# One graph network kernel: count matrices built one way and turned on load, run marks moved under other stages

## The chip, the cores and the metric

The kernel runs on one core of a Trainium2 chip. The metric is the device time of one execution in microseconds (us). The kernel before takes 4094.62 us (median of three runs, 4094.43 to 4096.85).

## What is computed

The reference is four graph layers one after another on 3,125 nodes with 64 features and 53,125 directed edges (25,000 random pairs both ways and one loop for each node), each layer behind a layer norm and a relu and added to its input:

```
h = max(layernorm(x), 0);  x = x + sage(sage1(h))       # two mean sums over the edges, into dst
h = max(layernorm(x), 0);  x = x + attend1(h, attr_32)  # softmax over the edges of each src
h = max(layernorm(x), 0);  x = x + gcn(h)               # one weighted sum over the edges, into src
h = max(layernorm(x), 0);  x = x + attend3(h, attr_2)   # softmax over the edges of each dst
```

Three of the sums over edges are plain ones: the first (`sage1`) and second (`sage2`) go from the source of an edge to its destination, the third (`gcn`) goes the other way round.

## The kernel before, in words

Nodes lie in 25 tiles of 128. The edges are sorted by pair of tiles (destination tile, source tile), so that a chunk of 128 edges has one source tile and one destination tile. For a plain sum each chunk becomes a count matrix of 128 x 128, of how many of its edges go from one node of the source tile to one of the destination tile; TensorE then multiplies the matrix with the rows of a tile, three times, since the rows are kept as three bf16 parts. There are 625 matrices for the first edges of each pair of tiles, whose tiles are known when the program is written (rows at fixed places), and 416 for the later ones, whose tiles are read from `pairs.offsets` at run time. An octet is eight such matrices; there are 131, and a quad (half an octet) is what one instruction makes. All engines are programmed by hand: each has its own order of instructions, with waits on semaphores, and stages stand one behind the other with a barrier between them.

The stages around the change, in order:

- `sort_dst` (`sort_and_multiply`): makes the matrices, uses them for the first sum and stores them in DRAM, and beside that sorts the edges by destination. For each of 261 quads VectorE compares the lanes of both ends with all 128 lanes (`hot`, L1208), TensorE multiplies the two one-hot halves to matrices (L1168), once for the way into `dst` and once for the way into `src`, ScalarE copies both from PSUM as bf16 (`held`, L1153), and SP stores both. The matrices into `dst` go on to `add_octet` (L1049 with tiles read at run time, L1052 with known ones). The sort (class `Placing`) goes in 52 groups of eight chunks: VectorE makes one-hot rows (`dve_hots`, L541 to L550), TensorE counts (`pe_before`, L515 and L518) and looks up (`pe_look`, L528 to L530), VectorE picks the slot (`dve_pick`, L571 to L580), and GpSimd scatters eight chunks of records (L686) as soon as the slot is there. A group begins at every second or third octet, a "slot" of the loop. On VectorE the whole of a group's work stands in front of the octet's two hots.
- `sort_src` (`sort_and_sum`): the second sum with the stored matrices into `dst`, loaded in four buffers (`HeldBlocks`, L1237), the sort by source, and the edge terms of the last layer. Here the rows of the later matrices are copied together by ScalarE beforehand (`LaterRows`, L1076), so that TensorE reads them at a fixed place.
- `mark_dst` and `mark_src` (`mark_runs`): for each sorted list, SP loads one word of each record (`lanes`, L926), TensorE spreads heads and ends of the columns, VectorE works out in 24 steps where runs of equal lanes begin and end, and SP stores two tables of rows for the attention passes.
- `start1`, `tables1`, `store1`: the layer norm, a matrix product, and the store of `keys_values`; then the first attention (`attend1`, which reads the marks of `src`).
- `gcn_sum` (`sum_blocks`): the third sum, with the stored matrices into `src`. Then the last attention (`attend3`, which reads the marks of `dst`).

Of the kernel before, what the change touches and what calls it, by code (L numbers as in the profile page):

```python
# [17 lines left out]
ALU = mybir.AluOpType  # L18
# [885 lines left out]
def mark_runs(nc, name, k, r, record, width):  # L904


    with ExitStack() as ctx:
        at = Stage(nc, ctx, name)
        lanes = at.sb("lanes", [P, CA])
        same, lone, part = at.sb("same", [P, CA]), at.sb("lone", [P, CA]), at.sb("part", [P, CA])  # L910
        heads_ps, ends_ps, tiles_ps, node_ps = at.ps("heads_ps", [P, 512]), at.ps("ends_ps", [P, 512]), at.ps("tiles_ps", [P, 512]), at.ps("node_ps", [P, 512])
        turn_ps = at.ps("turn_ps", [P, 4, P])
        turned, turned16, far = at.sb("turned", [P, 4, P]), at.sb("turned16", [P, 4, P], BF16), at.sb("far", [P, 4, P + 1])
        loaded, spread, stepped, cleared = at.gather_sem("loaded"), at.sem("spread"), at.sem("stepped"), at.sem("cleared")
        lanes_turned, rows_made, stored = at.sem("lanes_turned"), at.sem("rows_made"), at.sem("stored")
        blocks = [(0, 3, P), (3, 4, CA - 3 * P)]
        block = at.block()
        every = record.rearrange("(p c) w -> p c w", p=P)[:, :, 1].bitcast(F32)
        quarter = CA // 4

        @block.sync
        def _(sp):
            with nc.allow_non_contiguous_dma(reason="one word of each record"):
                for q in range(4):
                    part_of = slice(q * quarter, (q + 1) * quarter)
                    sp.dma_start(lanes[:, part_of], every[:, part_of]).then_inc(loaded, 16)  # L926
            sp.wait_ge(rows_made, 4)
            for low, high, n in blocks:
                chunks = slice(low * P, low * P + (high - low) * n)
                by_block = lambda ap: ap.rearrange("(q c) f -> c q f", c=n)  # L930
                sp.dma_start(by_block(r.lane_rows[chunks, :]), turned16[0:n, low:high, :]).then_inc(stored, 16)
                for h in range(r.heads):
                    sp.dma_start(by_block(r.far_rows[chunks, h * (P + 1):(h + 1) * (P + 1)]), far[0:n, low:high, :]).then_inc(stored, 16)
            sp.wait_ge(stored, 2 * 16 * (1 + r.heads))
# [1594 lines left out]
```

## Time and profile before

| | |
|---|---|
| median of three runs | 4094.62 us |
| the profiled execution's own time | 4094.71 us |
| its span, first to last instruction | 4092.8 us |
| TensorE busy (matmul; weight load) | 2633.9 us; 2222.5 us |
| VectorE, ScalarE, GpSimd busy | 2367.9, 1032.5, 2190.6 us |
| mean granted TensorE clock | 0.578 |
| bytes moved | 420.01 MB |

No engine is busy for more than two thirds of the span, since the stages have different limits: a stage has to be read by itself, by its own window and its own waits. The profiled execution stands 0.09 us above the median; 1.9 us lie outside its span.

### The profile page before, as it was taken

The numbers are of one execution on the slowest core, as the hardware profiler recorded it, in microseconds if no ns is written. First come the engines' busy times: TensorE is split into PE (matmuls) and PEld (weight loads), VectorE is DVE, ScalarE is ACT, GpSimd is POOL, SyncE is SP. The second block draws the span as 40 slices with busy tenths as digits, with TensorE's granted clock in tenths as the row PEclk, the third lists the DMA queues.
The fourth block names the chain that finished last, engine by engine and source line by source line (L and its number), as shares of the span: only waits on it lengthen the run. The fifth ranks groups of instructions, "written<-read, shape, count | busy, mean of one in ns | idle before, by whom it ended". The sixth has DMA issues, their size and how long they took to land. (4 is left out here: it accounts for less than half of the span.)

```text
span 4092.8 us, 97260 instructions
## 1 busy us (share of the span) xinstructions
PE 2633.9 (64%) x33372; PEld 2222.5 (54%) x33373; DVE 2367.9 (58%) x5708; ACT 1032.5 (25%) x2929; POOL 2190.6 (54%) x2408
## 2 busy tenths in 40 slices
PE   4666664677777766888881256666645745666663
PEld 3455552666666655778770145555544644555553
DVE  7777776665666644665641466666542035666664
ACT  1222221333333323444430011111125611111110
POOL 1777772455555542777770077777600007777770
PEclk6555555667666666666565655555557965555555
DMA  2422220444444433666658244444404603333340
GB/s 69 138 77 68 72 65 14 138 134 144 143 138 141 144 98 94 184 178 180 177 150 11 31 103 98 101 99 101 72 1 148 190 18 103 96 95 97 98 87 9
DMA packets 453000, 420.01 MB, mean 103 GB/s; under 512 B 267719, under 2 KB 313420, under 8 KB 452704
## 3 DMA queue, kind: packets, MB, share of 16 engines
q1 hardware_dynamic: 374922, 339.92, 30.9%
q0 software_dynamic: 68096, 66.33, 7.7%
q10 hardware_dynamic: 9686, 9.60, 0.7%
q8 instruction: 211, 3.46, 0.4%
q14 instruction: 85, 0.70, 0.1%
HBM read 309.26 MB, written 106.34 MB: 102 GB/s over the span
## 5 line engine op out<-in xcount | busy, mean ns | idle before, releaser
L1628 POOL DMA_INDIRECT attend_pass_rows<-mix_values,attend_pass_rec x440 | 448.6, 1019 | 143.3 <-issue 142.0
L1628 POOL DMA_INDIRECT attend_pass_rows<-keys_values,attend_pass_rec x440 | 448.4, 1019 | 130.7 <-issue 126.1
L686 POOL DMA_INDIRECT by_dst<-dst_edges_rec,dst_edges_slot x416 | 431.1, 1036 | 140.0 <-issue 139.1
L686 POOL DMA_INDIRECT by_pair<-pair_edges_rec,pair_edges_slot x416 | 400.7, 963 | 132.6 <-issue 132.3
L686 POOL DMA_INDIRECT by_src<-src_edges_rec,src_edges_slot x416 | 402.3, 967 | 128.6 <-issue 127.7
L1643 PE MATMUL attend_pass_bank<-attend_queries,attend_pass_turned 128*128 x2640 | 348.1, 234 | 8.1 <-issue 5.8
L1619 POOL MEMSET attend_pass_gate<- 128x2 f32 x2 | 0.2, 100 | 603.1 <-POOLq L111 603.1
L1643 PEld LDWEIGHTS attend_pass_bank<-attend_queries,attend_pass_turned 128*128 128x128 bf16 x2640 | 275.1, 104 | 69.9 <-issue 10.6
L1649 PE MATMUL attend_pass_bank<-all_ident,attend_pass_logits 128*32 128x128 f32 (+1 forms) x110 | 42.5, 386 | 383.9 <-DVE attend_pass_logits L1891 202.7
L1153 ACT CAST sort_dst_held_dst<-sort_dst_made_dst 128x512 bf16<-128x512 f32 x261 | 152.4, 584 | 508.2 <-PE sort_dst_made_dst L1168 508.1
L1208 DVE TENSOR_TENSOR sort_dst_hot<-all_firsts,all_lane_quads 128x1024 bf16<-128x1024 bf16 x157 | 109.1, 695 | 289.9 <-PE sort_dst_made_src L1168 289.9
L1649 PEld LDWEIGHTS attend_pass_bank<-all_ident,attend_pass_logits 128*32 128x32 f32 (+1 forms) x110 | 10.5, 95 | 398.4 <-issue 190.5
L1049 PE MATMUL sage_acc<-all_parts,sort_dst_held_dst 128*128 x1248 | 174.0, 226 | 77.4 <-issue 76.2
L1662 PE MATMUL attend_acc<-attend_pass_sent,attend_pass_inner 128*128 128x68 bf16 (+1 forms) x2640 | 167.1, 246 | 71.0 <-DVE attend_pass_sent L1712 71.0
L1662 PEld LDWEIGHTS attend_acc<-attend_pass_sent,attend_pass_inner 128*128 128x128 bf16 x2640 | 149.5, 132 | 102.3 <-issue 102.3
L1049 PEld LDWEIGHTS sage_acc<-all_parts,sort_dst_held_dst 128*128 128x128 bf16 x1248 | 127.7, 102 | 131.7 <-issue 94.2
L1168 PE MATMUL sort_dst_made_dst<-sort_dst_hot 128*128 128x128 bf16 x1041 | 165.3, 294 | 23.7 <-ACT sort_dst_held_dst L1153 23.7
L1776 ACT ACTIVATE attend_pass_whole<-attend_pass_shifted 128x32 f32<-128x32 f32 (+1 forms) x110 | 26.9, 244 | 594.7 <-DVE attend_pass_shifted L1741 594.7
L550 DVE SCALAR_TENSOR_TENSOR sort_pairs_same<-sort_pairs_key_rows,sort_pairs_keys,sort_pairs_fixed 128x128 bf16<-128x128 f32 x416 | 112.1, 343 | 102.6 <-ACT sort_pairs_keys L499 102.6
L1670 PE MATMUL attend_pass_runs_bank<-attend_pass_ends,attend_pass_sent 128*68 128x2 bf16 (+1 forms) x2640 | 171.4, 197 | 0.0
L1168 PE MATMUL sort_dst_made_src<-sort_dst_hot 128*128 128x128 bf16 x1041 | 169.3, 297 | 0.1
L1670 PEld LDWEIGHTS attend_pass_runs_bank<-attend_pass_ends,attend_pass_sent 128*68 128x68 bf16 (+1 forms) x2640 | 162.1, 165 | 5.5
(643 smaller groups left out, 7051.9 us busy)
## 6 DMA issues: line engine op xcount, KB each, us to landing
blocks_into_dst<-sort_dst_held_dst SPq DMA_DIRECT2D x130, 256.0 KB, 2.1
blocks_into_src<-sort_dst_held_src SPq DMA_DIRECT2D x130, 256.0 KB
sort_src_held<-blocks_into_dst SPq DMA_DIRECT2D x130, 256.0 KB
gcn_sum_held<-blocks_into_src SPq DMA_DIRECT2D x130, 256.0 KB, 3.1
sort_pairs_key_rows<-pair_edges_key_rows SPq DMA_DIRECT2D x52, 512.0 KB
sort_dst_key_rows<-dst_edges_key_rows SPq DMA_DIRECT2D x52, 512.0 KB
sort_src_key_rows<-src_edges_key_rows SPq DMA_DIRECT2D x52, 512.0 KB
edge_terms<-sort_src_terms SPq DMA_DIRECT2D x110, 128.0 KB
```

Of the source, the lines that this page charges most:

```text
L550: last = nc.vector.scalar_tensor_tensor(self.same[b][:, u, :], self.key_rows[b][:, u * P:(u + 1) * P], self.keys[b][:, u:u + 1], self.earlier,
L686: nc.gpsimd.indirect_dma_start(out=out, out_offset=bass.IndirectOffsetOnAxis(ap=e.place[:, c:c + 1], axis=0), in_=e.rec[:, c, :], in_offse ...
L1049: last = nc.tensor.matmul(sums[:, bass.ds(to[j], D)], block[:, j, :], of, start=False, stop=True, skip_group_check=True)
L1153: nc.scalar.copy(held[c][b][:, low:high, :], made_ps[c][:, 0:high - low, :]).then_inc(kept[c], 1)
L1168: last = nc.tensor.matmul(made_ps[c][:, j, :], hot[i % 2][:, 1 - c, :, j], hot[i % 2][:, c, :, j], start=True, stop=True)
L1208: nc.vector.tensor_tensor(hot[i % 2][:], places[:, :, t:t + QUAD].unsqueeze(2).to_broadcast([P, 2, P, QUAD]), k.lane_quads[:].unsqueeze(1) ...
L1628: nc.gpsimd.indirect_dma_start(out=w.rows[b][:, u, :], out_offset=None, in_=table, in_offset=bass.IndirectOffsetOnAxis(ap=rec[b][:, u, 0:1 ...
L1643: last = nc.tensor.matmul(front.asked(u), turned[b][:, u, :], queries[:, j, bass.ds(to[u], front.asks)], start=(j == 0), stop=(j == 2))
L1649: nc.tensor.transpose(logits_ps, w.logits[:], k.ident[:]).then_inc(logits_turned, 1)
L1662: last = nc.tensor.matmul(flat(acc[:])[:, bass.ds(to[u], W)], inner[b][:, u, :], sent[b][:, j, u, :], start=False, stop=True, skip_group_c ...
L1670: last = nc.tensor.matmul(runs_ps[:, u, :], sent[b][:, j, u, :], ends[b][:, u, :], start=(j == 0), stop=(j == 2))
L1776: nc.scalar.activation(w.weight, shifted[:].unsqueeze(2), ACT.Exp).then_inc(w.raised, 1)
```

## The change

Four things are changed, and a fifth follows from them.

1. `sort_dst` makes each matrix one way only, source lanes against destination lanes, and stores one table. One set of PSUM banks for two ways becomes two banks in turn for one (`made_ps[i % 2]`), and `hot` gets four buffers for two.
2. `gcn_sum` loads the same table with transposing loads, which turn each 128 x 128 matrix on the way in.
3. The rows of later matrices are copied together by ScalarE (`LaterRows`) in `sort_dst` too, and `pe_before` of the next group stands one octet later in TensorE's order.
4. The marks of `dst` leave their stage: their lanes are loaded in four parts in `sort_src`, and the rest is done in `gcn_sum` by SP, TensorE and VectorE. The lanes of `src` are loaded by SP at the start of `start1`, and the stage `mark_src` now comes behind `tables1` and takes the store of `keys_values` with it.

```
 def add_octet(nc, pairs, parts, acc, block, o, into, rows, between=None):
     if later:
-        to, frm = (...values_load... engines=[PE] ... for c in (into, 1 - into))
+        _, to = nc.values_load_multi_w_load_instructions(pairs.offsets[0:1, into, first:first + U], engines=[mybir.EngineType.PE], ...)
...
+        if later:
+            out, of = sums[:, bass.ds(to[j], D)], rows[:, j, :, :]
 # sort_and_multiply
-        hot = at.sb2("hot", [P, 2, P, QUAD], BF16)
-        made_ps = [at.ps(f"made_{n}", [P, QUAD, P]) for n in ("src", "dst")]
+        hot = [at.sb(f"hot{b}", [P, 2, P, QUAD], BF16) for b in range(HOTS)]
+        made_ps = at.ps2("made", [P, QUAD, P])
+        later = LaterRows(at, nc, pairs, parts, DST)
 # its SP
-                for c in each_end:
-                    sp.wait_ge(kept[c], quads_before(o + 1))
-                    sp.dma_start(by_end[c][o][:, 0:n * P], flat(held[c][o % 3][:, 0:n, :])).then_inc(...)
+                sp.wait_ge(kept, quads_before(o + 1))
+                sp.dma_start(by_octet[o][:, 0:n * P], flat(held[b][:, 0:n, :])).then_inc(stored[b], 16)
 # its ScalarE
+                if later.ahead(o) is not None:
+                    later.act(act, later.ahead(o), summed)
...
-                    for c in each_end:
-                        act.wait_ge(made[c], i + 1)
-                        nc.scalar.copy(held[c][b][:, low:high, :], made_ps[c][:, 0:high - low, :]).then_inc(kept[c], 1)
+                    act.wait_ge(made, i + 1)
+                    nc.scalar.copy(held[b][:, low:high, :], made_ps[i % 2][:, 0:high - low, :]).then_inc(kept, 1)
 # its TensorE
-                for c in each_end:
-                    if i > 0:
-                        pe.wait_ge(kept[c], i)
-                    for j in range(n):
-                        last = nc.tensor.matmul(made_ps[c][:, j, :], hot[i % 2][:, 1 - c, :, j], hot[i % 2][:, c, :, j], ...)
+                if i > 1:
+                    pe.wait_ge(kept, i - 1)
+                for j in range(n):
+                    last = nc.tensor.matmul(made_ps[i % 2][:, j, :], hot[i % HOTS][:, SRC, :, j], hot[i % HOTS][:, DST, :, j], ...)
...
                 if o in slots:
-                    g = slots[o]
-                    placing.pe_look(pe, g, g % 2)
-                    if g + 1 < G:
-                        placing.pe_before(pe, g + 1, (g + 1) % 2)
+                    placing.pe_look(pe, slots[o], slots[o] % 2)
+                if o - 1 in slots and slots[o - 1] + 1 < G:
+                    placing.pe_before(pe, slots[o - 1] + 1, (slots[o - 1] + 1) % 2)
 # its VectorE
-                    if i > 1:
-                        dve.wait_ge(made[SRC], i - 1)
+                    if i >= HOTS:
+                        dve.wait_ge(made, i - HOTS + 1)
 # HeldBlocks.sp_load
+        if self.turned:
+            sp.dma_start_transpose(self.held[b][:, 0:n, :], self.blocks[o][:, 0:n * P]).then_inc(self.loaded[b], 16)
 # sort_and_sum, SP
                 held.sp(sp, o)
+                if o % (OCTETS // 4) == OCTETS // 8:
+                    marks.load_part(sp, o // (OCTETS // 4))
 # sum_blocks (gcn_sum)
+        held = HeldBlocks(at, nc, pairs, parts, into, blocks, turned=True)
...
                 held.sp(sp, o)
+                if o == OCTETS // 2:
+                    marks.sp(sp)
+            marks.sp_end(sp)
...
+                if o == OCTETS // 8:
+                    marks.pe(pe)
                 held.pe(pe, pairs, parts, acc, o, into)
+
+        @block.vector
+        def _(dve):
+            marks.dve(dve)
 # build
-        mark_runs(nc, "mark_dst", k, into, by_dst, 4)
-        mark_runs(nc, "mark_src", k, outof, by_src, 34)
...
+        def load_lanes(sp):
+            for q in range(4):
+                marks[1].load_part(sp, q)
+        node_stage(nc, "start1", k, start1, roots=1, before=load_lanes)
         linear(nc, "tables1", k, wide, c.tables1, 196, c.tables1_bias, tall)
-        node_stage(nc, "store1", k, lambda o: None, [(by_tile(keys_values), tall[:, :, 0:P])])
+        mark_runs(nc, "mark_src", marks[1], [(by_tile(keys_values), tall[:, :, 0:P])])
```

`RunMarks` holds the body of the old `mark_runs`, cut by engine into `load_part`, `sp`, `pe` and `dve`, with the same instructions.

TensorE around a slot of `sort_dst`, before (`look` and `before` are the sort's two steps, `made` the matrices, `sage_acc` the first sum):

```order
L530 MATMUL sort_dst_look_ps<-all_ones,sort_dst_same 128x25
L515 MATMUL sort_dst_before_ps<-sort_dst_tiles,sort_dst_lanes 128x25 x28
L518 MATMUL sort_dst_before_ps<-sort_dst_tiles,sort_dst_lanes 128x25 x8
L1168 MATMUL sort_dst_made_dst<-sort_dst_hot 128x128 x4
L1168 MATMUL sort_dst_made_src<-sort_dst_hot 128x128 x4
L1052 MATMUL sage_acc<-all_parts,sort_dst_held_dst 128x64 x24
```

The same place now:

```order
L530 MATMUL sort_dst_look_ps<-all_ones,sort_dst_same 128x25
L1192 MATMUL sort_dst_made<-sort_dst_hot 128x128 x4
L1078 MATMUL sage_acc<-all_parts,sort_dst_held 128x64 x24
L1192 MATMUL sort_dst_made<-sort_dst_hot 128x128 x4
L515 MATMUL sort_dst_before_ps<-sort_dst_tiles,sort_dst_lanes 128x25 x28
L518 MATMUL sort_dst_before_ps<-sort_dst_tiles,sort_dst_lanes 128x25 x8
```

Two quads and the sum of the octet before now stand between the look and the next group's counting, and each quad has four matmuls for eight.

SP in `sort_src` at the first of the four parts of the lanes (octets 16, 48, 80 and 112), now:

```order
L1265 DMA sort_src_held<-blocks 128x1024
L1454 DMA edge_terms<-sort_src_terms 128x256
L1265 DMA sort_src_held<-blocks 128x1024
L916 DMA all_run_lanes_dst<-by_dst 128x110x1
L1454 DMA edge_terms<-sort_src_terms 128x256
L480 DMA sort_src_lane_rows<-src_edges_lane_rows 128x1024
L476 DMA sort_src_key_rows<-src_edges_key_rows 128x1024
```

Only the row of `all_run_lanes_dst` is new here; behind it on the same queue stand the rows that VectorE needs for the group after the next.

SP in `gcn_sum`, now (before, these were 131 loads L1237 of `gcn_sum_held<-blocks_into_src` and nothing else):

```order
L1263 DMA_TRANSPOSE gcn_sum_held<-blocks 128x8x128 x70
L932 DMA lane_rows_dst<-gcn_sum_turned 128x3x128
L934 DMA far_rows_dst<-gcn_sum_far 128x3x129 x2
L932 DMA lane_rows_dst<-gcn_sum_turned 56x128
L934 DMA far_rows_dst<-gcn_sum_far 56x129 x2
L1263 DMA_TRANSPOSE gcn_sum_held<-blocks 128x8x128 x59
```

All loads are transposing ones, and six stores of the marks stand between the loads.

## Rows read from the trace of the kernel before

**Rows 1.** Windows: stretch, length, busy us (instructions) of PE, PEld, DVE, ACT, POOL, PEclk, DMA, GB/s
```profile
711.00:1528.00 817.00, 620.32 (x8335) 536.25 (x8335) 488.90 (x1353) 284.86 (x574) 441.19 (x469) 0.65 0.43 136
2228.00:2294.00 66.00, 7.71 (x26) 4.43 (x26) 16.58 (x33) 0.00 (x0) 0.00 (x0) 0.53 0.89 19
3100.00:3267.00 167.00, 124.68 (x3127) 111.97 (x3127) 0.50 (x1) 109.94 (x416) 0.00 (x0) 0.95 0.69 207
```
**Rows 2.** Waits of `sort_dst`: who waited for whom, us in total, times, longest
```profile
DVE sort_dst_hot L1208 <- PE sort_dst_made_src L1168: 291.2, 157, 5.7
POOL sort_dst_gate L1219 <- DVE dst_edges_slot L580: 227.5, 48, 20.4
PE sort_dst_before_ps L515 <- DVE sort_dst_same L550: 83.0, 28, 5.1
```
**Rows 3.** Timeline of POOL in `sort_dst`: the first gate, the last scatter
```profile
731.71 0.21 POOL L1219 TENSOR_TENSOR sort_dst_gate<-sort_dst_gate 128x1 f32<-128x1 f32 x1 [20.44 <-DVE dst_edges_slot L580]
...
1519.02 0.96 POOL L686 DMA_INDIRECT by_dst<-dst_edges_rec,dst_edges_slot  x1 [0.30 <-issue]
```
**Rows 4.** Timeline of DVE in `sort_dst`: one group's work, then two hots
```profile
810.53 0.36 DVE L571 TENSOR_TENSOR sort_dst_picked<-sort_dst_look_ps,sort_dst_tiles 128x200 f32<-128x200 f32 x1
...
816.71 1.29 DVE L1208 TENSOR_TENSOR sort_dst_hot<-all_laters,all_lane_quads 128x1024 bf16<-128x1024 bf16 x2
```
**Rows 5.** Page, part 5: groups of instructions, busy us, mean ns, idle before
```profile
L686 POOL DMA_INDIRECT by_dst<-dst_edges_rec,dst_edges_slot x416 | 431.1, 1036 | 140.0 <-issue 139.1
L686 POOL DMA_INDIRECT by_src<-src_edges_rec,src_edges_slot x416 | 402.3, 967 | 128.6 <-issue 127.7
L1049 PE MATMUL sage_acc<-all_parts,sort_dst_held_dst 128*128 x1248 | 174.0, 226 | 77.4 <-issue 76.2
L1168 PE MATMUL sort_dst_made_src<-sort_dst_hot 128*128 128x128 bf16 x1041 | 169.3, 297 | 0.1
```
**Rows 6.** Waits of `sort_src`, columns as in Rows 2
```profile
PE sort_src_before_ps L515 <- DVE sort_src_same L550: 66.6, 25, 6.7
POOL sort_src_gate L1351 <- DVE src_edges_slot L580: 24.0, 6, 17.9
```
**Rows 7.** Tile `mark_dst_lanes`: SP's issue in ns, min/median/max; time to landing
```profile
L926 SPq DMA_DIRECT2D mark_dst_lanes<-by_dst x4: 390/7728/8231, 2164.4 to 2180.4; - x4
...
DMA to landing us min/median/max: 10.5/18.5/19.3
```
**Rows 8.** Timeline from `mark_dst` to the first attention
```profile
2164.43 24.22 SPq L926 DMA_DIRECT2D mark_dst_lanes<-by_dst  x4
...
2228.25 24.21 SPq L926 DMA_DIRECT2D mark_src_lanes<-by_src  x4
...
2262.98 1.84 PE L940 MATMUL mark_src_heads_ps<-mark_src_lanes,all_top_row 128*128 128x440 f32 x2 [32.89 <-DMA mark_src_lanes<-by_src]
...
2294.26 1.82 DVE L2419 TENSOR_TENSOR all_x<-all_x,all_wide 128x1600 f32<-128x1600 f32 x1 [9.32 <-PEq L111]
...
2306.66 1.82 DVE L1541 TENSOR_SCALAR all_wide<-start_centred 128x1600 f32<-128x1600 f32 x1
2309.93 0.72 ACT L1513 COPY tables_held<-all_wide 128x640 f32 x1 [5.67 <-PEq L1492]
...
2332.65 0.39 SPq L2235 DMA_DIRECT2D keys_values<-all_tall  x1
2340.69 1.64 DVE L2040 CAST attend_queries<-all_tall 128x1428 bf16<-128x1428 f32 x1 [8.95 <-PEq L111]
```
**Rows 9.** Tile `gcn_sum_held`: SP's issue in ns, first and last start; landing
```profile
L1237 SPq DMA_DIRECT2D gcn_sum_held<-blocks_into_src x131: 319/320/1498, 3100.6 to 3260.8; - x131
...
DMA to landing us min/median/max: 2.5/3.1/4.7
```
**Rows 10.** Timeline: the last scatter's successor in `sort_dst`, and the end of `gcn_sum`
```profile
1529.48 1.82 DVE L1476 TENSOR_TENSOR all_wide<-sage_acc,all_scale 128x1600 f32<-128x1600 f32 x1 [23.31 <-PEq L111]
...
3266.50 1.82 DVE L1476 TENSOR_TENSOR all_wide<-gcn_acc,all_scale 128x1600 f32<-128x1600 f32 x1 [166.94 <-PEq L111]
```

More of the change, by code:

```diff
@@ L907, in mark_runs @@
+def mark_runs(nc, name, marks, stores):
     with ExitStack() as ctx:
         at = Stage(nc, ctx, name)
[L909 to L913, printed above, removed]
@@ L922, in _ @@
         def _(sp):
[L923 to L933, printed above, removed]
@@ L1045, in add_octet @@
             between()
-        for part in range(3):
-            if later:
-                of = parts[:, part, :, :].rearrange("p t f -> p (t f)")[:, bass.ds(frm[j], D)] if rows is None else rows[:, j, part, :]
-                last = nc.tensor.matmul(sums[:, bass.ds(to[j], D)], block[:, j, :], of, start=False, stop=True, skip_group_check=True)
-            else:
-                ends = divmod(first + j, NT)[::-1]
-                last = nc.tensor.matmul(sums[:, ends[into] * D:(ends[into] + 1) * D], block[:, j, :], parts[:, part, ends[1 - into], :],
-                                        start=False, stop=True, skip_group_check=True)
+        if later:
+            out, of = sums[:, bass.ds(to[j], D)], rows[:, j, :, :]
+        else:
+            ends = divmod(first + j, NT)[::-1]
+            out, of = sums[:, ends[into] * D:(ends[into] + 1) * D], parts[:, :, ends[1 - into], :]
+        for part in range(3):
+            last = nc.tensor.matmul(out, block[:, j, :], of[:, part, :], start=False, stop=True, skip_group_check=True)
     return last
@@ L1258, in pe, with sort_and_sum @@
         pe.wait_ge(self.loaded[b], 16 * (o // self.COPIES + 1))
-        add_octet(self.nc, pairs, parts, acc, self.held[b], o, into, between, self.later.pe(pe, o)).then_inc(self.used, 1)
-def sort_and_sum(nc, name, k, e, r, out, filled, fills, pairs, parts, acc, blocks, into, terms):
+        add_octet(self.nc, pairs, parts, acc, self.held[b], o, into, self.later.pe(pe, o), between).then_inc(self.used, 1)
+def sort_and_sum(nc, name, k, e, r, out, filled, fills, pairs, parts, acc, blocks, into, terms, marks):
     with ExitStack() as ctx:
@@ L2451, in build @@
             acc = sums_of(sums, "gcn")
-            sum_blocks(nc, "gcn_sum", k, pairs, parts, acc, blocks[SRC], SRC)
+            sum_blocks(nc, "gcn_sum", k, pairs, parts, acc, blocks, SRC, marks[0])
             scale_sums(nc, "gcn_scale", acc, scale, summed)
```

220 lines of the change are left out of this document (127 added, 93 removed).

## The prediction

> **What bounds the kernel now.** No engine is busy throughout, so I read stage by stage: first the windows of the stages that the change touches, then in each the waits, then single instructions in the timeline.
>
> `sort_dst` takes 817 us, and every engine has slack there: TensorE is busy for 620, VectorE for 489, GpSimd for 441 [rows 1]. The waits say how that comes about. VectorE waits 291.2 us for TensorE before a hot (it has two buffers), TensorE waits 83.0 us in 28 pieces for VectorE's `same` rows before it can count the next group, and GpSimd waits 227.5 us for slots [rows 2]. So the two work in turns: VectorE does a group's sort while TensorE has no hots left, then TensorE catches up while VectorE waits. From the first gate at 731.7 to the last scatter at 1519.0 a group takes 787.3 / 52 = 15.1 us [rows 3]. The stage ends 9.5 us after the last scatter's end (1529.48 less 1519.98) [rows 3, 10].
>
> What GpSimd needs without waiting is the floor. Its 416 scatters into `by_dst` are busy for 431.1 us and have 140.0 us of issue between them; with 0.2 us for a gate that is (431.1 + 140.0) / 52 + 0.2 = 11.2 us a group. The same scatters in `sort_src`, mostly queued without a wait, make (402.3 + 128.6) / 52 + 0.2 = 10.4 [rows 3, 5].
>
> The marks are a different matter: `mark_dst` from 2164.4 to 2228.3 and `mark_src` after it are mostly a wait for four loads of single words. Each takes SP some 7.7 us, together 24.2; the last is there about 35 us after the first was issued, and TensorE idles 32.9 [rows 7, 8]. `gcn_sum` (3100.6 to 3266.5, 165.9 us) runs TensorE at a granted clock of 0.95, the higher level, and takes 1.27 us an octet; each load is there 2.5 to 4.7 us after its issue, and there are four buffers [rows 1, 9, 10].
>
> **`sort_dst`: one way only.** Out go 1,041 matmuls with 169.3 us of TensorE [rows 5], 261 copies on ScalarE and 131 stores on SP. TensorE keeps at most 620.3 - 169.3 = 451 us, 8.7 a group [rows 1, 5]. For the 416 later matrices the source tile is no longer read by TensorE: their sum now has 174.0 us of matmuls and 77.4 us of idle time for register work [rows 5], and part of both goes; I count it at nothing, since TensorE isn't the floor. ScalarE takes over 416 row copies; `gcn_sum` has the same number and is busy with them for 109.9 us [rows 1], less than what it loses here, so it stays far below the stage's length.
>
> VectorE's work does not shrink. A group is 6.2 us from its first pick to the next hot (810.53 to 816.71) and has five hots of 0.6 us (two in 1.29) [rows 4], so 9.2 us; by busy time it is 488.9 / 52 = 9.4 [rows 1]. What shrinks are its waits. With four hot buffers it can be two octets ahead, and `pe_before` one octet later finds `same` done, since TensorE first does two quads and a sum (the order around the slot shows it). The turn left is that VectorE's base of the next group needs this counting: two quads, a sum and the counting after the group's first hot, which by these rows ends near VectorE's next slot. I allow 0.5 us for it and get about 9.9 us a group, under GpSimd's 10.4 to 11.2. So **GpSimd becomes the bound**. I take 10.8, the middle: a queue in front of it removes the wait at each gate, but the same number of hots runs beside the same scatters, which is where they are longer than in `sort_src` (1,036 ns against 967) [rows 5]. The last scatter then ends at 731.7 + 52 x 10.8 = 1293.3, and the stage at 1302.8 for 1529.5: **-227 us**. At 10.4 it would be -247, at 11.2 -206.
>
> **`mark_dst` goes:** from its first load to the next stage's, **-63.8 us** in full [rows 8]. Three things pay for it.
> - `sort_src`: four loads on SP between those of the sum. The next transfer on SP then waits some 8 us (7.7 to 8.2 us held, 10.5 to landing) [rows 7]. TensorE already waits 66.6 us in 25 pieces for rows that hang on this queue, and GpSimd waits for slots only 24.0, 17.9 of it at the start, so the two run nearly level [rows 6]. What delays a group's rows by 8 us is paid in full where the next slot is two octets on: nothing at best, 4 x 8.2 = 33 at worst. Behind octet 112 a slot follows at 113 and the next at 115 (8 us), behind 16 one at 17 but the next only at 20 (half); behind 48 and 80 the rows come an octet or two later. I take **+12**.
> - `gcn_sum`, TensorE: one pass of the marks is 7.7 us of TensorE [rows 1]; six stores delay SP's loads by some 3. VectorE has nothing else there (0.5 us busy) [rows 1] and ScalarE's row copies don't wait for it. While TensorE does marks, the four buffers fill, so about half comes back: **+5**, between 0 and 11.
>
> **`mark_src`, `start1`, `store1`.** From 2228.25 to 2340.69 now 112.4 us [rows 8]. Later: `start1` lasts as long as SP's issue of the loads, 24.2, since the layer norm is shorter (2294.26 to 2308.48), with 1.45 to the next stage: 25.7. Then `tables1`, 22.7, under which the loads land; then the marks from where the lanes are there, 31.3 (2262.98 to 2294.26), and some 2 for the first matmul and the memsets, which the wait hid. `store1` (8.0) runs under the marks. Sum 81.7: **-30.7 us**.
>
> **The transposing loads** are the unknown: the trace of before has none. Below: nothing, if they land like the 131 plain loads of the same bytes (3.1 us). Nearest row: these same loads [rows 9]. I take one more transfer on top of the landing. At the stage's 207 GB/s [rows 1] an octet's 262,144 bytes are 1.27 us, so 4.37 us to landing. Load o + 4 is issued when octet o is used and must be there three octets later: 4.37 / 3 = 1.46 us an octet, 191 for 166: **+25 us**. Above: the rivals below. The Trainium skill ("DMA: Bandwidth & Descriptors", "Latency and other measured facts") gives transposing transfers 261 GB/s with scattered middle dims; an octet would then be an estimated 1.0 us, below TensorE's pace, and the sum 25 us lower. No run so far shows it.
>
> **Sum**, on the profiled execution's 4094.7 us, 0.1 above the median: 4094.7 - 226.7 - 63.8 - 30.7 + 12 + 5 + 25 = **3815.5**, say 3816.
>
> **The rivals.**
> - *The two engines go on in turns* (17%). If a group costs VectorE its 9.4 us and a wait as long as TensorE's of today (83.0 / 28 = 3.0 us) [rows 2], a group is 12.4 us; `sort_dst` ends at 1386, -143.5, and the kernel takes 3899. For it: the base still hangs on TensorE's counting. Against: two more buffers and the moved counting are aimed at just the two waits that are longest.
> - *Transposing loads at half the stage's rate* (10%): 2.53 us an octet, and the loads become the pace of `gcn_sum`, 332 us instead of 191: 3957. For it: the loads already land hardly in time (TensorE's clock is 0.95, it has no reserve of time to hide under).
> - *Slower than before* (4%): the eight 128 x 128 blocks of a load go one behind the other, each with its own trip. With the shortest landing of today, 2.5 us [rows 9], a load is 20 us, `gcn_sum` 2,620 us and the kernel some 6,250. It decides from 304 / 131 = 2.3 us more than 1.27, that is 3.6 us a load or 0.45 a block, where all other terms (-304) are used up. Against it: one instruction replaces one instruction, and all 16 queues can share its blocks. The Trainium skill ("VectorE: DVE Perf Modes", "The three transpose paths") states 1309 ns for one 128 x 128 block by DMA; eight in turn would be an estimated 10.5 us a load and the kernel near 5,000. No row here bears on it, and a single block's time holds a landing that eight can share.
> - *More than forecast* (5%): GpSimd at 10.4 and loads that land as now, 3766.
>
> **How the numbers follow.** The forecast has 63%. The range of 3770 to 3900 takes in the bounds of GpSimd's pace (+/-20), SP's four parts (-12, +21), loads up to 1.9 us an octet, and the first rival; about 18% are left out, most of it above. A measurement of this kernel tells about 0.2%, 8 us, from no change. Faster by more than that: 0.95; the same: 0.01, which only loads near 3.6 us an octet would give; slower: 0.04.
>
> **What would show it.** Right: the gate in `sort_dst` waits far less than 227.5 us and scatters follow one another every 10.4 to 11.2 us a group; TensorE's wait for `same` is nearly gone; no stage stands between `sort_src` and `start1`; `start1` lasts about 26 us; `gcn_sum` takes 185 to 210 us, with TensorE waiting for loads. Wrong: a VectorE that still waits over 100 us for matrices, `gcn_sum` over 250 us, or a `sort_src` longer by over 35.

## The result and the profile after

The changed kernel takes 3947.86 us (median of four runs, 3941.8 to 3952.96), beside 4095.74 before: a ratio of 0.9632 with a 95% interval of 0.9608 to 0.9656. It is faster by 148 us; 279 were forecast, and the time lies outside the range of 3770 to 3900. The profiled execution took 3952.96 us, the longest of the four, with a span of 3951.2.

Where the 141.6 us between the two spans came from, stage by stage (each from a row of the timeline to the same row after):

| stretch | before | after | difference | forecast |
|---|---|---|---|---|
| `sort_dst` up to its sum's scaling (since the program's start) | 1529.48 | 1383.60 | -145.9 | -226.7 |
| the two products behind it | 56.3 | 58.0 | +1.7 | 0 |
| `sort_src` up to its scaling | 576.3 | 613.9 | +37.6 | +12 |
| from there to `attend1`, marks included | 178.7 | 83.3 | -95.4 | -94.5 |
| `attend1` and what follows, up to `gcn_sum` | 759.9 | 759.2 | -0.7 | 0 |
| `gcn_sum` | 165.9 | 229.9 | +64.0 | +30 |
| the rest | 826.3 | 823.4 | -2.9 | 0 |

The removed stages came out to within a microsecond. Three terms were mis-sized, all the same way, by 81, 26 and 34 us, some 140 together.

**`sort_dst`.** The page's part 5 has the scatters of the changed kernel (they answer to [rows 5]):

```profile
L686 POOL DMA_INDIRECT by_dst<-dst_edges_rec,dst_edges_slot x416 | 499.2, 1200 | 123.3 <-issue 123.3
...
L686 POOL DMA_INDIRECT by_src<-src_edges_rec,src_edges_slot x416 | 402.3, 967 | 133.8 <-issue 132.6
```

The scatters into `by_dst` had taken 1,036 ns; they now take 1,200, while those into `by_src`, in the stage where there are no hots, are what they were. The waits of the stage, columns as in [rows 2]:

```profile
PE sort_dst_made L1192 <- DVE sort_dst_hot L1232: 127.3, 51, 3.6
...
POOL sort_dst_gate L1243 <- DVE dst_edges_slot L580: 18.5, 1, 18.5
...
PE sort_dst_before_ps L515 <- DVE sort_dst_same L550: 5.1, 1, 5.1
...
DVE sort_dst_hot L1232 <- PE sort_dst_made L1192: 0.7, 2, 0.4
```

VectorE's 291.2 us of waiting before hots are gone (0.7 are left), TensorE's wait for `same` fell from 83.0 us to one wait of 5.1, and GpSimd waits for a slot once, at the start (the gate is an addition of one element that stands in front of each group's scatters). So the turns were broken and GpSimd became the bound, as forecast; but it takes (1364.2 - 730.5) / 51 = 12.4 us a group, not 10.8. The windows of the stage (columns as in [rows 1]) show that it could do better:

```profile
900.00:1000.00 100.00, 74.24 (x1491) 68.32 (x1488) 96.39 (x274) 53.55 (x144) 80.64 (x69) 0.76 0.51 154
...
1200.00:1300.00 100.00, 12.80 (x247) 11.38 (x244) 9.07 (x25) 5.88 (x11) 76.97 (x85) 0.55 0.06 15
```

While VectorE works (96% busy) GpSimd gets through 69 instructions in 100 us; once VectorE is done, about 1,210, through 85. The timeline shows who holds it:

```profile
1009.88 0.95 POOL L686 DMA_INDIRECT by_dst<-dst_edges_rec,dst_edges_slot  x1 [0.30 <-issue]
...
1010.51 1.28 DVE L1232 TENSOR_TENSOR sort_dst_hot<-all_laters,all_lane_quads 128x1024 bf16<-128x1024 bf16 x2
...
1010.85 2.80 POOL L1243 TENSOR_TENSOR sort_dst_gate<-sort_dst_gate 128x1 f32<-128x1 f32 x1
...
1011.72 2.62 DVE L1232 TENSOR_TENSOR sort_dst_hot<-all_firsts,all_lane_quads 128x1024 bf16<-128x1024 bf16 x4
```

Six hots stand in a chain, and a gate, else 0.2 us, lasts 2.80. It ends at 1013.65; in the unmerged rows the first five hots follow one another without a gap until 1013.60, and the sixth begins at 1013.65. Over all 416 scatters of the stage, held against the rows of the hots: 322 that overlap no hot take 0.97 us on average, some 64 that overlap hots by over half a microsecond take 2.5. In the kernel before, the hots stood singly (157 times) or in pairs (52); here they stand in chains of four (25) and six (26).

**`sort_src`.** Its waits, and SP's timeline at the first of the four parts of the lanes:

```profile
PE sort_src_before_ps L515 <- DVE sort_src_same L550: 81.5, 26, 11.3
DVE sort_src_turned L546 <- DMA sort_src_lane_rows<-src_edges_lane_rows: 74.2, 29, 10.2
...
POOL sort_src_gate L1382 <- DVE src_edges_slot L580: 56.4, 19, 18.9
```

```profile
1532.25 0.44 SPq L916 DMA_DIRECT2D all_run_lanes_dst<-by_dst  x1
1532.73 9.76 SPq L1454 DMA_DIRECT2D edge_terms<-sort_src_terms  x1
1542.58 0.38 SPq L480 DMA_DIRECT2D sort_src_lane_rows<-src_edges_lane_rows  x1
```

The load itself is issued in 0.44 us, the transfer behind it holds SP for 9.76, and the lane rows come 10 us late. Gate by gate, set against the kernel before, GpSimd falls back by 6, 7, 3 and 7 us at the four places, and by some 15 more in between; what the 15 hang on is not shown.

**`gcn_sum`.** The tile of the loads (columns as in [rows 9]) and a window in the middle of the stage:

```profile
L1263 SPq DMA_TRANSPOSE gcn_sum_held<-blocks x131: 1230/1307/2797, 2897.9 to 3120.3; - x131
...
DMA to landing us min/median/max: 3.1/4.3/5.8
```

```profile
3000.00:3040.00 40.00, 23.76 (x552) 22.22 (x552) 0.00 (x0) 18.90 (x72) 0.00 (x0) 0.83 1.00 163
```

A load lands 4.3 us after its issue, for 4.37 forecast; but an octet takes (229.9 - 4.6) / 131 = 1.72 us (4.6 us pass before the first matmul). Each load holds SP for 1.31 us (median), where a plain one held it for 0.32 [rows 9]. The DMA share is 1.00 at 163 GB/s in this window, where plain loads moved 207 at a share of 0.69 [rows 1]. TensorE's granted clock over the stage is 0.80, for 0.95 before; how much of the 64 us that carries is not shown.

### The profile page after: what moved, and what is told of

It is laid out like the page before. It is cut to its first block and busy times, and to the rows that moved or that the text cites. A ratio compares the mean times of both kernels' runs of the same rounds, so it can differ in the third digit from the quotient of the medians.

```text
span 3951.2 us, 94649 instructions
## 1 busy us (share of the span) xinstructions
PE 2387.3 (60%) x32326; PEld 2036.0 (52%) x32332; DVE 2354.8 (60%) x5708; ACT 1014.1 (26%) x3084; POOL 2267.6 (57%) x2408
## 5 line engine op out<-in xcount | busy, mean ns | idle before, releaser
L686 POOL DMA_INDIRECT by_dst<-dst_edges_rec,dst_edges_slot x416 | 499.2, 1200 | 123.3 <-issue 123.3
L1192 PE MATMUL sort_dst_made<-sort_dst_hot 128*128 128x128 bf16 x1041 | 160.7, 295 | 127.3 <-DVE sort_dst_hot L1232 127.3
L1690 PEld LDWEIGHTS attend_pass_bank<-all_ident,attend_pass_logits 128*32 128x32 f32 (+1 forms) x110 | 10.5, 95 | 398.0 <-issue 188.7
L1178 ACT CAST sort_dst_held<-sort_dst_made 128x512 bf16<-128x512 f32 x261 | 151.2, 584 | 226.9 <-PE sort_dst_made L1192 224.2
L1192 PEld LDWEIGHTS sort_dst_made<-sort_dst_hot 128*128 128x128 bf16 x1041 | 98.9, 121 | 133.0 <-DVE sort_dst_hot L1232 132.6
L1799 ACT CAST attend_pass_sent<-attend_pass_rest 128x544 bf16<-128x544 f32 (+1 forms) x110 | 70.2, 638 | 362.8 <-DVE attend_pass_rest L1749 362.8
L1101 ACT COPY gcn_sum_later_rows<-all_parts 128x192 bf16 x416 | 109.9, 347 | 123.3 <-PE gcn_acc L1078 104.5
L550 DVE SCALAR_TENSOR_TENSOR sort_src_same<-sort_src_key_rows,sort_src_keys,sort_src_before_ps 128x128 bf16<-128x128 f32 x416 | 112.0, 341 | 37.2 <-DMA sort_src_key_rows<-src_edges_key_rows 37.1
```

The source lines that it names most:

```text
L550: last = nc.vector.scalar_tensor_tensor(self.same[b][:, u, :], self.key_rows[b][:, u * P:(u + 1) * P], self.keys[b][:, u:u + 1], self.earlier,
L686: nc.gpsimd.indirect_dma_start(out=out, out_offset=bass.IndirectOffsetOnAxis(ap=e.place[:, c:c + 1], axis=0), in_=e.rec[:, c, :], in_offse ...
L1101: last = self.nc.scalar.copy(self.rows[n % self.COPIES][:, j, :, :], self.source[:, :, bass.ds(at[j], D)])
L1178: nc.scalar.copy(held[b][:, low:high, :], made_ps[i % 2][:, 0:high - low, :]).then_inc(kept, 1)
L1192: last = nc.tensor.matmul(made_ps[i % 2][:, j, :], hot[i % HOTS][:, SRC, :, j], hot[i % HOTS][:, DST, :, j], start=True, stop=True)
L1690: nc.tensor.transpose(logits_ps, w.logits[:], k.ident[:]).then_inc(logits_turned, 1)
```

## The experiments

All start from the changed kernel, and each is compared with it stage by stage, in one profiled execution; for the last four there are medians of four runs, the others ran once. Stages that an edit doesn't touch show what such a comparison can tell: `sort_dst` ended between 1383.2 and 1385.1 us in the five executions that leave it alone, `gcn_sum` took 228 to 235 us in six.

### sort_dst: what lengthens the scatters

**spread**: the hots of the octets up to the next slot are issued one at a time between the steps of the sort: behind the base, and in `dve_hots` behind the lanes and twice among the eight `same`.

```
             placing.dve_base(dve, g, g % 2)
+            one_hot()
             if g + 1 < G:
-                placing.dve_hots(dve, g + 1, (g + 1) % 2, (g + 1) // 2)
+                placing.dve_hots(dve, g + 1, (g + 1) % 2, (g + 1) // 2, one_hot)
+            while quads:
+                one_hot()
```

> One change to the changed kernel: in sort_dst VectorE issues the hots of the octets up to the next slot one at a time between the steps of the group's sort (after the base, after the lane rows, inside the eight same rows), where they stood in chains of two to six behind it. Same instructions, same work. Theory C (chains): GpSimd is held while hots run back to back, since 64 scatters that overlap hots by over half a us take 2.48 us on average in the changed kernel and the 322 that overlap none take 0.97; then the scatters' mean falls from 1,200 to 1,000 to 1,050 ns, a group takes 10.4 to 11.0 us, and the stage ends 70 to 100 us earlier (its mean's multiplication at 1,285 to 1,315 for 1,383.6). Rival T (traffic): scatters are longer because more bytes move in a shorter stage; then the mean stays at 1,150 to 1,250 ns, and the stage ends within 15 us of 1,383.6.

The kernel took 3882.1 us. The stage ended at 1324.7, 58.9 us earlier, and GpSimd took 11.25 us a group:

```profile
L689 POOL DMA_INDIRECT by_dst<-dst_edges_rec,dst_edges_slot x416 | 441.7, 1062 | 124.3 <-issue 124.2 <-DVE dst_edges_slot L583 0.2
```

The same instructions in another order take the scatters from 1,200 to 1,062 ns (1,050 at most were expected), while the stage moves as many bytes a second as before this edit (157 GB/s between 900 and 1,000, for 154). Traffic is out. The stage ended 10 us after what theory C expected, and this piece of its timeline shows why, and what it is in a hot that holds GpSimd:

```profile
1003.26 0.96 POOL L689 DMA_INDIRECT by_dst<-dst_edges_rec,dst_edges_slot  x1 [0.30 <-issue]
...
1003.36 1.21 DVE L543 TENSOR_TENSOR sort_dst_lanes<-dst_edges_lane,sort_dst_before_ps 128x1024 bf16<-128x1024 bf16 x1
...
1004.50 0.68 DVE L1226 TENSOR_TENSOR sort_dst_hot<-all_laters,all_lane_quads 128x1024 bf16<-128x1024 bf16 x1
...
1004.52 1.48 POOL L689 DMA_INDIRECT by_dst<-dst_edges_rec,dst_edges_slot  x1 [0.30 <-issue]
```

A single hot can still cost the scatter beside it half a microsecond (1.48 for 0.96). The comparison of lanes (L543), as large and longer, costs its neighbour nothing: its second input lies in PSUM, where a hot has both in SBUF. The contrast is one between two instructions, not one edit.

**hot_f32**: the table of lanes in float32.

```
-    k.lane_quads[:].unsqueeze(1).to_broadcast([P, 2, P, QUAD]), ALU.is_equal).then_inc(hots, 1)
+    k.lane_quads32[:].unsqueeze(1).to_broadcast([P, 2, P, QUAD]), ALU.is_equal).then_inc(hots, 1)
```

> One change to the changed kernel: the table of lanes that a hot compares with is kept in float32 for bf16, so that a hot (128x1024) takes longer, by the other comparisons of this size some 1.2 us for 0.64. Same results. Theory F (the fast two-byte form holds GpSimd): scatters fall to 960 to 1,000 ns, and VectorE, at 9.7 + 5 x 0.58 = 12.6 us a group, becomes the bound; the stage ends between 1,380 and 1,420. Theory S (a comparison with both inputs in SBUF holds GpSimd, whatever its form): the chains hold twice as long, the scatters' mean rises to 1,350 to 1,600 ns. Rival T (traffic): scatters stay near 1,200 ns or fall a little with the slower stage, to 1,100 at least.

4130.2 us; the stage ended at 1552.7. Hots take 1,213 ns, as long as L543, and the scatters 1,627:

```profile
L687 POOL DMA_INDIRECT by_dst<-dst_edges_rec,dst_edges_slot x416 | 677.0, 1627 | 122.0 <-issue 122.0
```

```profile
998.37 2.35 DVE L1233 TENSOR_TENSOR sort_dst_hot<-all_laters,all_lane_quads 128x1024 bf16<-128x1024 bf16 x2
998.62 7.48 POOL L687 DMA_INDIRECT by_dst<-dst_edges_rec,dst_edges_slot  x1 [0.30 <-issue]
...
1000.64 4.62 DVE L1233 TENSOR_TENSOR sort_dst_hot<-all_firsts,all_lane_quads 128x1024 bf16<-128x1024 bf16 x4
...
1006.40 0.96 POOL L687 DMA_INDIRECT by_dst<-dst_edges_rec,dst_edges_slot  x1 [0.30 <-issue]
```

Theory S holds, with a mean 27 ns above its range, and F falls: a scatter that begins beside the first hot of a chain of six ends 0.84 us behind the last, after 7.48 us. So the slow form holds GpSimd too, for as long as the chain lasts. Here a hot is as long as L543 and differs from it in where its second input lies; 48 scatters of this run that overlap L543 (now L544) and the small comparison before it, and nothing else of VectorE, take 0.96 us on average. A hot that reads its lanes from PSUM was not tried.

**hots2** and **before_early** take back one edit each.

```
-    HOTS, HELD = 4, 3
+    HOTS, HELD = 2, 3
```

> One change to the changed kernel: sort_dst has two hot buffers for four, as before the change. Theory N (buffers broke the turns): VectorE waits for TensorE before hots again, over 100 us in sum, a group takes 13 to 15 us and the stage ends at 1,410 to 1,520. Rival O (one-way matrices and the moved counting did): VectorE stays under 10.5 us a group; then, as chains of hots are at most two or so long, theory C makes GpSimd faster, the scatters' mean falls to 1,030 to 1,120 ns and the stage ends at 1,310 to 1,360 for 1,383.6.

3903.8 us: with two buffers the kernel is 44 us *faster*. VectorE waits for TensorE again, but only for 100.3 us, and by these waits the hots stand apart:

```profile
L686 POOL DMA_INDIRECT by_dst<-dst_edges_rec,dst_edges_slot x416 | 443.6, 1066 | 129.8 <-issue 129.8
```

```profile
DVE sort_dst_hot L1232 <- PE sort_dst_made L1192: 100.3, 104, 1.3
```

The stage ended at 1339.3, in the range that rival O and theory C give together. Rival O's condition did not hold, though: VectorE's last hot ends at 1314.6, that is 11.3 us a group and not under 10.5, and GpSimd waits for slots again, 34.7 us in 17 pieces for 18.5 in one. VectorE and GpSimd run nearly level here, and the gain is that of the shorter scatters. The buffers that were to relieve VectorE made the chains.

```
             placing.pe_look(pe, slots[o], slots[o] % 2)
-        if o - 1 in slots and slots[o - 1] + 1 < G:
-            placing.pe_before(pe, slots[o - 1] + 1, (slots[o - 1] + 1) % 2)
+            if slots[o] + 1 < G:
+                placing.pe_before(pe, slots[o] + 1, (slots[o] + 1) % 2)
```

> One change to the changed kernel: TensorE's counting of the next group (pe_before) stands right behind the look again, as before the change. Theory G (GpSimd bounds the stage with time to spare on the others): TensorE waits for the same rows again, some 100 us, and VectorE a little, but the stage ends within 15 us of 1,383.6. Rival O (the moved counting is what broke the turns): VectorE takes over 12.4 us a group, GpSimd waits for slots again (over 50 us), and the stage ends after 1,400.

3965.9 us; the stage ended at 1396.4, 12.8 us later, with 79.3 us of TensorE's wait back and GpSimd still never waiting after its first slot. Theory G: the moved counting is worth little here. So each of these two edits can go alone without the turns coming back in full, and both_2buf below shows the same of the second way. The rows at fixed places were not tried alone, so which of the edits broke the turns stays open.

### sort_src: the lanes

**lanes_sage** issues the four loads in the two products ahead of the stage, two in each.

```
 # sort_src, SP
-    if o % (OCTETS // 4) == OCTETS // 8:
-        marks.load_part(sp, o // (OCTETS // 4))
 # build
+    linear(nc, "sage1", ..., before=lambda sp: [marks[0].load_part(sp, q) for q in (0, 1)])
+    linear(nc, "sage2", ..., before=lambda sp: [marks[0].load_part(sp, q) for q in (2, 3)])
```

> One change to the changed kernel: the four loads of the lanes of dst are issued in the two matrix products between sort_dst and sort_src (two in each, where SP has nothing to do and by_dst is finished), not in sort_src. Theory Q (queue): each of the four holds up the rows behind it on SP's queue, and GpSimd and TensorE, which run level, never make it up; then sort_src goes back from 613.9 us (1,441.6 to 2,055.5) to 572 to 582, GpSimd's wait for slots from 56.4 to about 24 us, and the products' stages grow by 3 us at most; kernel 3,905 to 3,915. Rival R (rewritten sum): sort_src is longer because the sum's instructions or its one table changed; then it stays at 600 to 615.

3919.6 us. `sort_src` took 582.4 us (1439.13 to 2021.53), GpSimd's wait for slots was 26.3 us, near the 24.0 of the kernel before, and the products took 54.4. Theory Q: by this pair of executions the four loads were worth 31.5 of the 37.6 us. From the scaling of `sort_dst` to that of `sort_src`, the eight executions that keep the four loads there take 660 to 673 us, the five that move them 635 to 642, and the kernel before took 632.5. So the loads are worth some 29 us, and the 5 that are left for the rewritten sum are within the scatter. SP's row in the two products, where nothing waits for it:

```profile
1387.45 29.41 SPq L916 DMA_DIRECT2D all_run_lanes_dst<-by_dst  x4
```

### gcn_sum: rate, instructions or landing

**gcn_halves**, **gcn_8bufs** and **gcn_plain**:

```
 # gcn_halves
-    sp.dma_start_transpose(self.held[b][:, 0:n, :], self.blocks[o][:, 0:n * P])
+    for low in range(0, n, QUAD):
+        sp.dma_start_transpose(self.held[b][:, low:high, :], self.blocks[o][:, low * P:high * P])
 # gcn_8bufs
-    HeldBlocks(at, nc, pairs, parts, into, blocks, turned=True)
+    HeldBlocks(at, nc, pairs, parts, into, blocks, turned=True, copies=8)
 # gcn_plain
+    HeldBlocks(at, nc, pairs, parts, into, blocks, turned=False)
```

> One change to the changed kernel: each transposing load of gcn_sum is issued as two, of four matrices each. Same bytes, same results. Theory B (the transposing transfers run at their own rate, 159 GB/s in the changed kernel, that is 1.65 us for 262,144 bytes): an octet still takes 1.65 us and gcn_sum 225 to 240 us. Rival I (each transposing instruction holds SP's queue for its 1.3 us): two are 2.6 us or more an octet, gcn_sum 340 us or more.

4085.3 us; `gcn_sum` took 371.2.

```profile
L1265 SPq DMA_TRANSPOSE gcn_sum_held<-blocks x261: 1189/1267/2517, 2891.3 to 3256.2; - x131
```

```profile
3000.00:3040.00 40.00, 21.46 (x360) 19.23 (x360) 0.00 (x0) 12.15 (x48) 0.00 (x0) 0.53 0.48 97
```

Half the bytes hold SP as long (1,267 ns), and the DMA share is 0.48: here rival I decides. So each transposing instruction takes SP 1.2 to 1.3 us at least, and some take up to 2.5.

> One change to the changed kernel: gcn_sum holds eight buffers of matrices for four. Same results. Theory B (rate): still 1.65 us an octet, gcn_sum 222 to 232 us for 229.9. Rival L (landing; the prediction's own mechanism, a load that lands 4.3 us after its issue with four buffers): with eight the landing is covered, and gcn_sum falls to 170 to 180 us.

3926.7 us; `gcn_sum` took 210.8, between the two theories (a window of the stage, then the tile of its loads):

```profile
3000.00:3040.00 40.00, 25.77 (x576) 23.73 (x576) 0.00 (x0) 21.20 (x80) 0.00 (x0) 0.84 1.00 178
```

```profile
L1263 SPq DMA_TRANSPOSE gcn_sum_held<-blocks x131: 1231/1308/3026, 2889.9 to 3092.7; - x131
...
DMA to landing us min/median/max: 3.4/4.3/6.0
```

Four buffers cost 19 us. With eight the loads run at 166 to 178 GB/s, 1.57 us an octet over the whole stage, and what sets this pace can be read from the trace: no buffer does, since a load is issued some 6 us after its buffer came free (0.8 us at the least, where TensorE does the marks). SP does: it begins an issue 0.04 us after the last (median), and the 131 issues take 195 of the 205 us from the first to the end of the last, 1.49 each on average (median 1.31; every fifth or so takes 1.6 to 3.0). A load still lands 4.3 us after its issue, and when one is issued no more than three others are under way. With four buffers a load was issued 0.6 us on average after its buffer came free, up to 2.5 (4.3 behind the stores of the marks); in the kernel before it was 0.05. So theory B's rate of the transfers is not needed to explain the pace, and it is not shown; whether the transfers lengthen some of SP's issues stays open.

> One change to the changed kernel: gcn_sum loads the matrices plainly, so the third sum goes the wrong way round; all else as it was, the marks in this stage too. Theory B (rate of the transposing transfers): gcn_sum falls from 229.9 to 168 to 176 us, that is the 165.9 of before and the marks' 5 or so, SP's issue to 0.32 us each and the landing to 3.1. Rival M (marks): the marks' matmuls and six stores carry a good part of the 64 us; then 185 us or more stay.

3901.8 us; `gcn_sum` took 183.1, between the theories again. With four buffers turning costs 229.9 - 183.1 = 46.8 us, which leaves 17.2 for the marks with their stores: while TensorE does them (octets 16 to 19) the stage falls behind by some 6 us; the other 11 are spread over later octets, and what they hang on is not shown.

### Versions made of the findings

**best_a** joins spread hots (six places for four), the lanes of `dst` in the products, half of the lanes of `src` in `tables1`, and eight buffers in `gcn_sum`; **best_b** adds a second table for every second octet:

```
+BOTH = [o for o in range(OCTETS) if o % 2 == 0]
+    ways(o): (DST, SRC) if o in BOTH else (DST,)
 # HeldBlocks
-    if self.turned:
+    if self.turned and o not in BOTH:
         sp.dma_start_transpose(...)
```

> Four edits to the changed kernel together, same results: hots one at a time in six places of the group's sort (spread had four places and left one or two hots in a row at the end); the lanes of dst loaded in the two products (as lanes_sage); two of the four loads of the lanes of src moved from start1 into tables1; eight buffers in gcn_sum. If the causes are independent, their gains add up: 66 us from the spread (3,947.9 to 3,882.1) and 5 to 10 for the last pairs of hots, 28 to 31 from the lanes of dst, 9 to 11 from the lanes of src (start1 then lasts as long as the norm, 15 us, and not 24), 19 to 21 from the buffers: 3,810 to 3,828. Rival: GpSimd's stages are tied to one another through nothing, but if sort_dst is held by something else than chains, its part stays at 66 or less: 3,828 to 3,845.

3813.07 us (3810.24 to 3813.96), 0.9305 of the kernel before (0.929 to 0.9321). `sort_dst` ended at 1309.2, 74.4 us before the changed kernel, with scatters of 1,032 ns and 11.0 us a group; `gcn_sum` took 208.5. The gains add up.

> best_a, and sort_dst makes the matrices of every second octet both ways and stores them in a second table, which gcn_sum loads plainly; the other octets it still loads transposed. Same results. Theory B (the transposing transfers' rate bounds gcn_sum, GpSimd bounds sort_dst): plain and transposed loads in turn are about 1.2 us an octet, under TensorE's 1.27, so gcn_sum falls from 211 to 175 to 185 us, and the 85 us of TensorE and 75 of ScalarE more in sort_dst are hidden, since both have been done 100 us before GpSimd: 25 to 36 us under best_a. Rival P (VectorE, TensorE and ScalarE hang together in sort_dst, and more work on two of them makes hots wait and slots late): sort_dst grows by 20 us or more and most of the gain is given back.

3768.66 us (3758.59 to 3776.05), 0.919 of the kernel before (0.9171 to 0.9209), 179 us under the changed kernel and 44 under best_a, for 25 to 36 expected. `sort_dst` ended 6.1 us later than in best_a and `gcn_sum` took 158.8, under the 175 to 185 of theory B and less than the 165.9 of the kernel before, which had four buffers:

```profile
2790.00:2950.00 160.00, 126.80 (x3153) 115.17 (x3153) 17.35 (x34) 109.26 (x416) 0.00 (x0) 0.94 1.11 220
```

The DMA share is 1.11 at 220 GB/s here, so the 1.00 of the windows above was no ceiling.

**both_all** (`BOTH = list(range(OCTETS))`) and **both_2buf** (two buffers for the second table) turn nothing on load:

> best_b with every octet made both ways, so nothing is turned on load any more (the second table has one buffer in sort_dst). Same results. The question is what making the matrices one way was worth. Theory H (hidden): in best_b the second way of every second octet cost sort_dst 6 us, with TensorE busy for 78% while it works and done about 60 us before GpSimd; all octets add as much again, some 85 us of TensorE and 75 of ScalarE, which then work until GpSimd ends: the stage ends at 1,315 to 1,335, gcn_sum stays at 153 to 160 (TensorE's pace), the kernel takes 3,760 to 3,790. Rival K (the one buffer and TensorE make the three engines the bound): the stage ends after 1,345 and the kernel takes over 3,795.

3959.75 us (ratio 0.9665, 0.9644 to 0.9685): rival K, and the waits name it (this row is of the stage up to 1330 us; over the whole stage they are 298.8).

```profile
ACT sort_dst_held L1200 <- DMA blocks_into_src<-sort_dst_held_src: 218.5, 84, 5.1
```

ScalarE waits above all for the one buffer to be stored; GpSimd waits for slots again, 223.5 us in all, and `sort_dst` ended at 1519.8.

> both_all with two buffers for the second table in sort_dst (ScalarE waited 218 us there for stores out of the one), paid for by two copies of the later rows for three. Same results. Theory H (hidden): with that wait gone the second way runs beside GpSimd; the stage ends at 1,315 to 1,350 and the kernel takes 3,745 to 3,785, since gcn_sum takes the 142.5 us of both_all. Rival K (TensorE, at two products a quad with one PSUM bank each, is the bound): the stage ends after 1,370 and the kernel takes over 3,800.

3766.71 us (3766.37 to 3770.6), ratio 0.9187 (0.9171 to 0.9204), the same as best_b. `sort_dst` ended at 1320.3, `gcn_sum` took 142.8:

```profile
900.00:1000.00 100.00, 81.48 (x1486) 76.73 (x1486) 84.02 (x237) 68.71 (x174) 78.74 (x84) 0.83 0.62 196
```

TensorE, ScalarE and the stores of the second way all fit beside GpSimd, which does its 84 instructions in 100 us here. The 169 us of matmuls that the change took out of `sort_dst`, with their copies and stores, are worth 11 us there (1320.3 for best_a's 1309.2) once the order is right. Both versions have eight buffers in `gcn_sum` and the marks in it; there the plain loads take 142.8 us for 208.5, so that with eight buffers turning costs 65.7 us, more than the 46.8 with four. The 142.8 are 1.09 us an octet: the 1.27 of the kernel before was not TensorE's own pace, but what four buffers let through.

## Why the prediction was wrong, step by step

- **`sort_dst`: the step that failed is "I take 10.8, the middle".** GpSimd did become the bound, and VectorE's estimate of 9.9 us a group was right (52 groups between 711 and about 1,210 are 9.6). But the floor was built from scatters measured beside hots that stood singly or in pairs (1,036 ns), and the prediction says that "the same number of hots runs beside the same scatters". Their number was the same, their arrangement was not: four buffers let VectorE run them in chains, and a chain without gaps holds whatever GpSimd has begun until it ends. Against the prediction's own floor of 11.2 us a group, scatters of 1,200 ns for 1,036 add 68 us, gates of 0.39 us for 0.2 add 10, and 123.3 us of issue for 140.0 give back 17: 61 of the 81 us (spread, hots2 and hot_f32 show the cause in both directions). The other 20 are the step from 11.2 down to 10.8; best_a, the best order that was tried, takes 11.0. The term of -226.7 was -145.9. That this is near the -143.5 of the rival of turns, and 12.4 us a group is that rival's number too, is chance: in the trace there are no turns.
- **`sort_src`: the term of +12 was +37.6, of which the four loads are some 29 to 31.5** (lanes_sage). The upper bound of 4 x 8.2 = 33 was near the truth. What failed is "nothing at best" and the halving behind it: the step counted slack between slots as time that comes back. GpSimd's delays against the kernel before, gate by gate, are not made up between one place and the next.
- **`gcn_sum`: +25 for the loads was +46.8, +5 for the marks was +17.2.** The step that failed is "4.37 / 3 = 1.46 us an octet". The landing was forecast to a tenth, 4.37 for 4.3 us, and four buffers cost 19 us (gcn_8bufs), so this part of the mechanism was there. But the step prices a load by its landing alone and puts SP's own time at nothing: a transposing load holds SP for 1.31 us (median; 1.44 on average) where a plain one held it for 0.32, so that loads stand behind one another on SP before they are issued (0.6 us on average with four buffers, for 0.05 before); with eight buffers SP's issue is the pace, 1.57 us an octet. The prediction weighed the 261 GB/s of the Trainium skill ("DMA: Bandwidth & Descriptors", "Latency and other measured facts"), by which the loads would have kept ahead of TensorE; the runs show 163 with four buffers and 166 to 178 with eight, and the measurement decides. The rival of half the stage's rate had the loads as the pace of the stage, as it came, but for a reason that is not shown, and with 2.53 us an octet for 1.72. Its argument that TensorE has no reserve was wrong: both_2buf does an octet in 1.09 us.
- **The marks' stages were right**: -95.4 for -94.5. SP held `start1` for 24.28 us, as it had held the stage of the marks:

```profile
2057.92 24.28 SPq L916 DMA_DIRECT2D all_run_lanes_src<-by_src  x4
```

- **The range failed with its first term.** It took GpSimd's pace to be known to 20 us either way, from rows of two stages in which hots stood at most in pairs; it was off by 81. The other two misses, 26 and 34, had the same sign, and the range left no room for all three. (The price of "more than forecast" is 3,770 by its own terms, not 3766; nothing hangs on it.)

## What to carry to other kernels

A floor for an engine holds only for the company it was measured in: if a change makes another engine run the same instructions closer together, look at each row that overlaps them before taking a mean from the trace. More buffers in front of an engine that is not the bound can cost time; here two were 44 us better than four, until the order was spread by hand. When an edit takes work off an engine with slack in order to move cost to a transfer elsewhere, price the work at what the stage gains without it: the second way of the matrices costs 11 us beside GpSimd, turning on load cost 47 with four buffers and 66 with eight. And when a load changes its kind, price the time for which it holds the queue that issues it beside the time to its landing: here SP's 1.3 us for 0.32 became the pace of a stage.

## What the hardware showed that was not expected

- GpSimd is held by a comparison of VectorE with both inputs in SBUF, in the form of 0.68 us and in that of 1.21 us, and not by one of the same size and 1.21 us whose second input is in PSUM (scatters of 0.96 us beside it). The Trainium skill ("SBUF — State Buffer", "Who interferes with whom") has the first half as a rule, for GpSimd instructions that read SBUF; these runs agree, and show it for indirect scatters (7.48 us for 0.96) and for a gate of one element (2.80 us for 0.2). There is a shorter hold beside `turned` (L546, 0.52 us, one input tensor in SBUF), whose cause is not shown: the 7 scatters of the changed kernel that overlap only it and `same` take 1.20 us.
- Comparisons without a gap between them let nothing of GpSimd through: the scatter of 7.48 us began beside the first of six and ended 0.84 us behind the last. A gap of 0.05 us was enough for the gate of 2.80 us, which ended in it, before the sixth hot.
- A transposing load holds SP's queue for 1.2 to 1.3 us (median), whether it moves 128 KB or 256, where a plain load of 256 KB takes 0.32. With this queue never empty the loads of 256 KB moved 166 to 178 GB/s; whether the transfers have a limit of their own near this is not shown.
